# A last stage that stores and sums its rows in halves and spreads its products, with GpSimd making the low parts of the output weights

## The chip, the cores and the metric

The kernel runs on all eight cores of one Trainium2 chip as one program. Each core owns four of the 32 batches (OWN = 4). The metric is the device time of the slowest core, in microseconds; the kernel before took 1381.58 us, the median of three runs (1379.28 to 1386.8).

In the profile PE is TensorE (PEld its weight loads), DVE is VectorE, ACT is ScalarE, POOL is GpSimd and SP is SyncE, which issues the DMAs here. Every engine works through its own list of instructions in order and waits on semaphores.

## What is computed

Two layers follow each other on x and ctx of shape 32 x 128 x 1024. Layer 0 is a linear cross attention over all batches and a gated memory lookup; layer 1 is an attention with 32 query heads and 8 key heads, and a product with a matrix of signs. Cut to what the change touches, with LN for the normalisation over a row:

```python
probs = softmax(q @ k.T * HEAD_DIM ** -0.5)          # L1 attention, per head
o     = probs @ v                                     # heads side by side: 128 x 1024
x3    = x2 + o @ Wo                                   # output projection and residual
x4    = x3 + softplus(scale) * (LN(x3) @ sign)        # the last feed-forward, the output
```

A float32 product is made of three TensorE products of rounded parts: high by high, low by high and high by low, where the low part of a matrix is the matrix less its high part.

## The kernel before

The program has three blocks one after the other, called a, b and c here after the first letter of their tile names: `layer0_attention` (a, until about 1075 us of the span), `layer0_ffn_layer1_heads` (b) and `layer1_out_and_ffn` (c, from 1276 us). A block ends on all engines together, so no engine starts on block c before the last one has ended block b.

**Block b, last turn.** The heads of batch 3 are worked in steps s = 0 to 9, eight groups of four heads (g = 0 to 7). TensorE makes a group's scores (`score`), VectorE takes the maximum (`less_max`), ScalarE the exponential (`exp_scores`), VectorE inverts the sum (`invert_sum`), GpSimd normalises (line 1448, `b_prob`), TensorE turns the probabilities three steps later (`turn_probs`), ScalarE copies them (`copy_probT`), and `weigh_values` makes four groups' output at once. Into the same steps a table of numbers, `WO_SPLIT_AT`, puts the eight slices of the output weights Wo, which have come into `wo_raw` by DMA: ScalarE rounds slice n to its high part (`high_wo`, line 1702), VectorE subtracts it (`low_wo`, line 1892, into `wide_weights`), and TensorE uses both at the steps of `WO_USED_AT` in `project_out`, which is the output projection of batch 0. GpSimd also makes the low part of the heads' outputs of batches 0 and 1 behind groups 3 and 7 (`low_out`, line 1438). SyncE's last DMA of the block is the store of `b_o` of batch 3 to `o_scratch` (line 1401), and then SyncE waits until it, and all other stores of the block, have landed; this wait stands in front of the end of the block.

**Block c.** GpSimd first makes an identity matrix (`make_identity`, lines 99 and 101), for which TensorE waits ahead of its first product. Then for each batch: the output projection `out_proj` (two halves of 24 products; batch 0 has it already from block b), `add_o` on VectorE (line 2169 adds x2, lines 2173 and 2176 the statistics), `norm` on GpSimd (four small operations, lines 2066 to 2072), `c_h` on ScalarE (line 2154), eight transposes on TensorE (line 2110, into `t_wide`), the high part on ScalarE (`hT[0]`, line 2159), the low part on VectorE (`hT[1]`, line 2197), the product with the signs (two halves of 24 products into `s_wide`), and on VectorE one operation of 1024 columns that makes y (line 2203), which SyncE stores whole (line 2045). Beside it the sign matrix is split in eight slices at the start, high on ScalarE (line 2145) and low on VectorE (line 2181), and the heads' outputs of batches 2 and 3 come back from `o_scratch` (line 2031) and are split (`split_o`, lines 2133 and 2061). There are two buffers for x2, one pair `hT` and one `s_wide`. TensorE's own order in a step is, by the code:

```python
                for t in range(KT):
                    mm = nc.tensor.transpose(t_wide[:, t * P:(t + 1) * P], h[:, t * P:(t + 1) * P], ident[:, :])
                mm.then_inc(h_turned.sem, 1)
                if later is not None and i.index == 0:
                    out_proj(later, 0)
                if later is not None:
                    out_proj(later, 1)
                need(pe, hT_low, i, 1)
                need(pe, y_made, i.before(1), 1)
```

so the product with the signs of a batch follows the transposes of the same batch; in the last two steps `later` is None and nothing stands between them.

Of the kernel before, what the change touches and what calls it, by code (L numbers as in the profile page):

```python
# [23 lines left out]
P = 128  # L24
# [18 lines left out]
WO_SPLIT_AT = {4: (0,), 5: (1,), 6: (2,), 7: (3,), 8: (4, 5), 9: (6, 7)}  # L43
# [1198 lines left out]
def layer0_ffn_layer1_heads(nc, sems, w, f, wide_weights, next_raw, next_loaded, keep, rows, x1_dram, kv_dram, x2_dram, o_dram):  # L1242
# [6 lines left out]
    with ExitStack() as ctx:  # L1249
# [113 lines left out]
        def _(sp):  # L1363
# [46 lines left out]
            for p in range(2):  # L1410
                sp.wait_ge(x2_out.sems[p], 16 * (OWN // 2))
                sp.wait_ge(o_out.sems[p], 16 * (OWN // 2))

        @block.gpsimd
        def _(pool):
# [18 lines left out]

            def low_out(b):
# [172 lines left out]
        def _(act):  # L1608
# [102 lines left out]
            def turn(eng, before, i, qk, ffn, first):  # L1711
                for s in range(STEPS):
# [14 lines left out]
                    if i is not None and i.index == OWN - 1:  # L1727
                        for n in WO_SPLIT_AT.get(s, ()):
                            high_wo(n)
# [51 lines left out]
        def _(dve):  # L1781
# [108 lines left out]
            def low_wo(n):  # L1890
                dve.wait_ge(s_wq_high, KT + n + 1)
                nc.vector.tensor_tensor(wq[0][:, n], next_raw[0][:, n], f.wo_hi[:, n].bitcast(F32),
                                        ALU.subtract).then_inc(s_wq_low, 1)

# [3 lines left out]
            def turn(eng, before, i, qk, ffn, first):  # L1898
                for s in range(STEPS):
# [6 lines left out]
                    if i is not None and i.index == OWN - 1:  # L1906
                        for n in WO_SPLIT_AT.get(s, ()):
                            low_wo(n)
# [47 lines left out]
def layer1_out_and_ffn(nc, sems, w, f, wide_weights, weights_raw, weights_loaded, x2_dram, o_dram, out, y_out):  # L1956

    with ExitStack() as ctx:
# [21 lines left out]
        ident = sb("ident", [P, P])  # L1980
# [18 lines left out]
        s_ident, s_const = sem("ident_made"), sem("consts_made")  # L1999
        s_high, s_low = sem("weights_high"), sem("weights_low")  # L2000
        s_soft_dve, s_soft_act = sem("softplus_dve"), sem("softplus_act")
        o_in, x2_in = dma_signal("o_in"), dma_signal("x2_in")
# [8 lines left out]
        f_ready = signal("f_ready", 1)  # L2011
        y_made = signal("y_made", 1)
# [10 lines left out]
        def _(sp):  # L2023
            def load_x2(i):
                need(sp, y_made, i.before(2), 1)
                sp.dma_start(x2[i.odd][:, :], x2_dram[i.index]).then_inc(x2_in.sems[i.odd], 16)

            def load_o(i):

                need(sp, o_ready, i.before(3), 1)  # L2030
                sp.dma_start(o_raw[i.odd][:, :, :].rearrange("p t c -> p (t c)"), o_dram[i.index]).then_inc(o_in.sems[i.odd], 16)

            load_x2(Batch(0))
            sp.dma_start(soft[:, 0:1], w["L1_ffn_scale"].partition_broadcast(P)).then_inc(s_scale, 16)
            load_o(Batch(2))

            def fill(eng, i):
                load_x2(Batch(1))
                load_o(Batch(3))

            def step(eng, i, nxt):
                if nxt is not None and nxt.index < OWN - 1:
                    load_x2(nxt.after())
# [271 lines left out]
```

## Time and profile before

| what | us |
|---|---|
| median of three runs | 1381.58 |
| the profiled execution's own time | 1379.91 |
| its span on the slowest core, core 1 | 1378.1 |
| spans of the eight cores | 1369.2 to 1378.1 |
| PE busy over the span | 1280.6 (93%) |
| end of block b's last store issue to first DMA of block c | 1273.14 to 1276.27 |
| first to last product of block c on TensorE | 1277.26 to 1373.69 |

Times in the trace are counted from the span's start. A product of 512 columns starts 0.23 us after the one before it at the full clock and 0.43 us after it at half; the profile's duration of 0.39 us is longer than that since products overlap. "Idle before" in a row is the time that the engine waited, and the arrow names what ended the wait.

### The profile page before, as it was taken

What the parts mean: (1) busy time and instruction counts of PE and PEld (TensorE: products, weight loads), DVE (VectorE), ACT (ScalarE), POOL (GpSimd) and SP (SyncE); (2) the same over time, 40 slices, a digit from 0 to 9 for tenths busy, and PEclk for the clock granted to TensorE, in tenths of its full rate; (3) what the DMA queues carried; (4) which work ended last, traced back from release to release, by engine and by line L of the source; (5) the groups of instructions that cost most, each with busy time, mean ns of one, the idle gap of its engine ahead of it and who ended that gap; (6) DMA issues with size and microseconds to landing.
All of it is one profiled execution on the core that took longest, in us unless ns stands there. A gap on an engine that the chain in (4) does not pass through costs nothing. (4 is left out here: it accounts for less than half of the span.)

```text
span 1378.1 us, 19502 instructions; the slowest of 8 cores (1369.2 to 1378.1 us)
## 1 busy us (share of the span) xinstructions
PE 1280.6 (93%) x6442; PEld 958.5 (70%) x6442; DVE 1132.0 (82%) x1543; ACT 957.5 (69%) x1674; POOL 997.2 (72%) x770
## 2 busy tenths in 40 slices
PE   4899999999999999999999999999898488887897
PEld 2577777777777777777777777777676366654685
DVE  4989999999999999999999999999853578855512
ACT  4588788787887787887877887877763457765400
POOL 2589999999999999899999999998972233233300
PEclk8999999999999999999999999999999599988899
DMA  4756655554554456554554456545711500153101
GB/s 132 143 135 147 163 135 128 129 127 111 120 140 108 108 116 130 125 121 109 142 118 108 109 128 126 129 108 115 191 42 54 183 31 30 42 184 122 67 31 61
DMA packets 166184, 156.57 MB, mean 114 GB/s; under 512 B 11842, under 2 KB 145796, under 8 KB 164804
## 3 DMA queue, kind: packets, MB, share of 16 engines
q1 hardware_dynamic: 166084, 155.33, 46.1%
q8 instruction: 52, 0.85, 0.3%
q14 instruction: 48, 0.39, 0.1%
HBM read 78.74 MB, written 9.44 MB: 64 GB/s over the span
## 5 line engine op out<-in xcount | busy, mean ns | idle before, releaser
L675 POOL TENSOR_TENSOR a_q_T_lo<-a_q_T_raw,a_q_T_hi 128x512 fp32r<-128x512 f32 x256 | 329.0, 1285 | 53.5 <-ACT a_q_T_raw L988 53.5
L758 PE MATMUL a_qT_and_c<-a_k_expT,a_ctxT 128*128 128x512 f32 x512 | 265.4, 600 | 2.7 <-issue 2.7
L667 POOL TENSOR_TENSOR a_q_sm<-a_q_sm,a_q_inv 128x1024 f32<-128x1024 f32 x128 | 243.8, 1905 | 8.0 <-DVE a_q_inv L1152 8.0
L987 ACT CAST a_q_T_hi<-a_qT_and_c 128x512 fp32r<-128x512 f32 x256 | 150.1, 586 | 94.4 <-PE a_qT_and_c L766 91.7
L766 PEld LDWEIGHTS a_qT_and_c<-a_ident,a_q_sm 128*128 128x128 f32 x1024 | 125.4, 144 | 67.0 <-issue 57.8
L973 ACT ACTIVATE a_k_exp<-a_k_bank,a_k_neg 128x1024 f32<-128x1024 f32 x126 | 141.6, 1124 | 43.0 <-DVE a_k_neg L1128 43.0
L1128 DVE TENSOR_REDUCE a_k_neg<-a_k_bank 128x1 f32<-128x1024 f32 x126 | 150.3, 1193 | 21.1 <-PE a_k_bank L94 21.1
L1148 DVE TENSOR_REDUCE a_q_sum<-a_q_sm 128x16 f32<-128x1024 f32 x128 | 153.8, 1201 | 13.1 <-ACT a_q_sm L978 13.1
L1142 DVE TENSOR_TENSOR a_q_sm<-a_q_wide,a_q_neg 128x1024 f32<-128x1024 f32 x128 | 156.8, 1225 | 4.4
L1139 DVE TENSOR_REDUCE a_q_neg<-a_q_wide 128x16 f32<-128x1024 f32 x128 | 150.6, 1176 | 9.6 <-PE a_q_wide L94 9.6
L766 PE MATMUL a_qT_and_c<-a_ident,a_q_sm 128*128 128x128 f32 x1024 | 155.3, 274 | 2.0 <-ACT a_q_T_raw L988 2.0
L1134 DVE STREAM_TRANSPOSE a_k_blocks<-a_k_exp 128x1024 f32<-128x1024 f32 x128 | 154.8, 1227 | 0.2
L92 PE MATMUL a_k_bank<-a_ctx_hi,a_wkT_hi 128*128 128x512 f32 x252 | 130.7, 519 | 24.9 <-ACT a_k_exp L973 14.5
L988 ACT COPY a_q_T_raw<-a_qT_and_c 128x512 f32<-128x512 f32 x256 | 152.6, 596 | 0.0
L978 ACT ACTIVATE a_q_sm<-a_q_sm 128x1024 f32<-128x1024 f32 x128 | 136.7, 1068 | 4.1 <-DVE a_q_sm L1142 4.1
L92 PE MATMUL a_q_wide<-a_wqT_hi,a_xn_hl_hi 128*128 128x512 f32 x256 | 111.8, 437 | 0.5 <-DVE a_q_sm L1142 0.4
L758 PEld LDWEIGHTS a_qT_and_c<-a_k_expT,a_ctxT 128*128 128x128 f32 x512 | 89.1, 189 | 21.6 <-issue 8.6
L94 PE MATMUL a_k_bank<-a_ctx_hi,a_wkT_lo 128*128 128x512 f32 x252 | 101.2, 402 | 0.0
L94 PE MATMUL a_q_wide<-a_wqT_hi,a_xn_hl_lo 128*128 128x512 f32 x256 | 101.2, 395 | 0.0
L92 PE MATMUL a_o_bank<-a_q_T_hi,a_mix_hl_hi 128*128 128x512 f32 x256 | 100.2, 391 | 0.0
L93 PE MATMUL a_q_wide<-a_wqT_lo,a_xn_hl_hi 128*128 128x512 f32 x256 | 100.1, 391 | 0.0
L94 PE MATMUL a_o_bank<-a_q_T_hi,a_mix_hl_lo 128*128 128x512 f32 x256 | 100.0, 391 | 0.0
(289 smaller groups left out, 2920.8 us busy)
## 6 DMA issues: line engine op xcount, KB each, us to landing
a_k_expT<-a_k_blocks SPq DMA_DIRECT2D x512, 128.0 KB, 3.3
a_ctx_raw<-in_ctx_dram SPq DMA_DIRECT2D x32, 512.0 KB, 7.1
a_x<-in_x_dram SPq DMA_DIRECT2D x32, 512.0 KB, 6.4
a_ctxT<-in_ctx_T_dram SPq DMA_DIRECT2D x32, 512.0 KB, 5.4
b_wq_raw<-in_L_xattn_Wq_dram SPq DMA_DIRECT2D x8, 512.0 KB, 10.7
wo_raw<-in_L_xattn_Wo_dram SPq DMA_DIRECT2D x4, 1024.0 KB, 11.7
sign_raw<-in_L_ffn_sign_dram SPq DMA_DIRECT2D x4, 1024.0 KB, 12.2
x_scratch<-a_o SPq DMA_DIRECT2D x4, 512.0 KB, 2.6
```

Source lines behind the costliest of these rows:

```text
L92: nc.tensor.matmul(out, lhs[0], rhs[0], start=first, stop=False)
L94: return nc.tensor.matmul(out, lhs[1], rhs[0], start=False, stop=last)
L667: nc.gpsimd.tensor_tensor(sm, sm, q_inv[n % 2][:, :].unsqueeze(2).to_broadcast([P, 2 * H0, D0]), ALU.mult).then_inc(q_normed, 1)
L675: nc.gpsimd.tensor_tensor(lo, raw, hi.bitcast(F32), ALU.subtract).then_inc(q_low, 1)
L758: nc.tensor.matmul(c_bank[:, :], ctxT[i % 2][:, m], k_expT[i % 2][:, m], start=(m == 0), stop=(m == KT - 1)).then_inc(c_step, 1)
L766: mm = nc.tensor.transpose(qT_bank[:, t * P:(t + 1) * P], q_sm[s // 2 % NPAIR][:, at:at + P], ident[:, :])
L988: nc.scalar.copy(raw, qT_bank[:, :]).then_inc(q_stored, 1)
L1128: nc.vector.tensor_reduce(k_neg[:, t:t + 1], key_bank(i, t)[:, :], AX.X, ALU.max, negate=True).then_inc(k_maxed, 1)
L1134: nc.vector.transpose(k_blocks[i % 2][:, :, t], k_exp[t % NKE][:, :].rearrange("p (b n) -> p b n", n=QUAD)).then_inc(k_turned, 1)
L1139: nc.vector.tensor_reduce(q_neg[n % 2][:, :], qv, AX.X, ALU.max, negate=True).then_inc(q_maxed, 1)
L1142: nc.vector.tensor_tensor(q_sm[n % NPAIR][:, :].rearrange("p (h d) -> p h d", d=D0), qv, q_neg[n % 2][:, :].unsqueeze(2).to_broadcast([P, ...
L1148: nc.vector.tensor_reduce(q_sum[n % 2][:, :], q_sm[n % NPAIR][:, :].rearrange("p (h d) -> p h d", d=D0), AX.X, ALU.add).then_inc(q_summed, 1)
```

## The change

In block b the low parts of Wo move from VectorE to GpSimd: `low_wo` stands behind the normalisations of groups 2, 4, 5, 6 and 7 (`WO_LOW_BEHIND`), and ScalarE makes the high parts one step earlier (`WO_HIGH_AT`). The block ends without waiting for its stores; SyncE waits in block c, ahead of the load that reads what was stored. In block c the identity of block b is used again, all four x2 have their own buffer and are loaded at once, `hT` exists twice, TensorE's order is laid so that each batch's transposes stand between the two halves of the product of the batch before, VectorE adds batch 0 ahead of the sign's low parts, and y is made and stored in halves of 512 columns.

```diff
-WO_SPLIT_AT = {4: (0,), 5: (1,), 6: (2,), 7: (3,), 8: (4, 5), 9: (6, 7)}
+WO_HIGH_AT = {3: (0,), 4: (1,), 5: (2,), 6: (3,), 7: (4, 5), 8: (6, 7)}
+WO_LOW_BEHIND = {2: (0,), 4: (1,), 5: (2, 3), 6: (4, 5), 7: (6, 7)}
...
-            for p in range(2):
-                sp.wait_ge(x2_out.sems[p], 16 * (OWN // 2))
-                sp.wait_ge(o_out.sems[p], 16 * (OWN // 2))
+            f.x2_out, f.o_out = x2_out, o_out
...
+            def low_wo(n):
+                pool.wait_ge(s_wq_high, KT + n + 1)
+                nc.gpsimd.tensor_tensor(wq[0][:, n], next_raw[0][:, n], f.wo_hi[:, n].bitcast(F32),
+                                        ALU.subtract).then_inc(s_wq_low, 1)
...
                         if i.index == OWN - 1 and g in (3, 7):
                             low_out(g // 4)
+                        if i.index == OWN - 1:
+                            for n in WO_LOW_BEHIND.get(g, ()):
+                                low_wo(n)
...
-        ident = sb("ident", [P, P])
+        sb("ident_kept", [P, P])
+        ident = f.ident
...
-        x2 = [sb(f"x2_{p}", [P, DM]) for p in range(2)]
+        x2 = [sb(f"x2_{i}", [P, DM]) for i in range(OWN)]
...
-        hT = both("hT", [P, KT, P])
+        hT = [both(f"hT{p}", [P, KT, P]) for p in range(2)]
...
             load_x2(Batch(0))
+            load_o(Batch(2))
+            load_x2(Batch(1))
             sp.dma_start(soft[:, 0:1], w["L1_ffn_scale"].partition_broadcast(P)).then_inc(s_scale, 16)
-            load_o(Batch(2))
...
-            make_identity(nc, pool, ident, s_ident)
...
-            pe.wait_ge(s_ident, 2)
...
+            def sign_proj(i, half):
+                if half == 0:
+                    need(pe, hT_low, i, 1)
+                need(pe, y_made, i.before(1), half + 1)
...
+                mm.then_inc(f_ready.sem, 1)
...
+            def fill(eng, i):
+                out_proj(Batch(1), 0)
+                out_proj(Batch(1), 1)
+                turn_h(Batch(0))
+                out_proj(Batch(2), 0)
+
+            def step(eng, i, nxt):
+                sign_proj(i, 0)
+                if i.index == 0:
+                    out_proj(Batch(2), 1)
+                    turn_h(nxt)
+                elif i.index == 1:
+                    out_proj(Batch(3), 0)
+                    out_proj(Batch(3), 1)
+                    turn_h(nxt)
+                elif nxt is not None:
+                    turn_h(nxt)
+                sign_proj(i, 1)
...
+            def add_f(i, half):
+                cols = slice(half * HALF, (half + 1) * HALF)
+                need(dve, f_ready, i, half + 1)
+                if half == 0:
+                    need(dve, y_out, i.before(2), 2)
+                nc.vector.scalar_tensor_tensor(y[i.odd][:, cols], s_wide[:, cols], soft[:, 4:5], x3[i.index][:, cols],
+                                               ALU.mult, ALU.add).then_inc(y_made.sem, 1)
+
+            add_o(Batch(0))
             for n in range(KT):
                 dve.wait_ge(s_high, n + 1)
```

GpSimd's list for the heads of the last batch, up to the end of block b, before (the sixteen normalisations of the last two batches are its two `b_prob` rows of 12 and 4):

```order
L1448 TENSOR_TENSOR b_prob<-b_prob,b_s_inv 128x512 x12
L1438 TENSOR_TENSOR b_out_lo<-b_out_raw,b_out_hi 128x1024
L1448 TENSOR_TENSOR b_prob<-b_prob,b_s_inv 128x512 x4
L1438 TENSOR_TENSOR b_out_lo<-b_out_raw,b_out_hi 128x1024
L1249 UNCONDITIONAL_BRANCH
```

and the same place now:

```order
L1452 TENSOR_TENSOR b_prob<-b_prob,b_s_inv 128x512 x11
L1436 TENSOR_TENSOR wide_weights<-wo_raw,b_wo_hi 128x1024
L1452 TENSOR_TENSOR b_prob<-b_prob,b_s_inv 128x512
L1442 TENSOR_TENSOR b_out_lo<-b_out_raw,b_out_hi 128x1024
L1452 TENSOR_TENSOR b_prob<-b_prob,b_s_inv 128x512
L1436 TENSOR_TENSOR wide_weights<-wo_raw,b_wo_hi 128x1024
L1452 TENSOR_TENSOR b_prob<-b_prob,b_s_inv 128x512
L1436 TENSOR_TENSOR wide_weights<-wo_raw,b_wo_hi 128x1024 x2
L1452 TENSOR_TENSOR b_prob<-b_prob,b_s_inv 128x512
L1436 TENSOR_TENSOR wide_weights<-wo_raw,b_wo_hi 128x1024 x2
L1452 TENSOR_TENSOR b_prob<-b_prob,b_s_inv 128x512
L1442 TENSOR_TENSOR b_out_lo<-b_out_raw,b_out_hi 128x1024
```

Five of the eight normalisations now stand behind at least one subtraction of 1024 columns, and two more subtractions (slices 6 and 7) follow the last `b_out_lo`.

TensorE's list around the transposes of batch 3 in block c, before (row 3891 of its list):

```order
L93 MATMUL c_s_wide<-wide_weights1,c_hT_hi 128x512
L94 MATMUL c_s_wide<-c_sign_hi,c_hT_lo 128x512
L2110 MATMUL c_t_wide<-c_ident,c_h 128x128 x8
L92 MATMUL c_s_wide<-c_sign_hi,c_hT_hi 128x512
L93 MATMUL c_s_wide<-wide_weights1,c_hT_hi 128x512
```

and now (row 3867):

```order
L94 MATMUL c_s_wide<-wide_weights1,c_hT0_hi 128x512
L95 MATMUL c_s_wide<-c_sign_hi,c_hT0_lo 128x512
L2103 MATMUL c_t_wide<-b_ident,c_h 128x128 x8
L93 MATMUL c_s_wide<-c_sign_hi,c_hT0_hi 128x512
L94 MATMUL c_s_wide<-wide_weights1,c_hT0_hi 128x512
```

Before, the products behind the transposes read their result; now 24 products on `hT0`, which is batch 2, stand between the transposes of batch 3 and the first product that reads them.

## Rows read from the trace of the kernel before

**Rows 1.** Windows of block c, PE alone: stretch, length, busy (count), clock, DMA share, GB/s.

```profile
1277.20:1283.00 5.80, 5.74 (x14) 0.50 0.79 268
...
1294.60:1300.30 5.70, 5.69 (x18) 0.51 0.00 0
1343.00:1346.30 3.30, 0.94 (x10) 1.00 0.28 47
1357.60:1361.00 3.40, 1.04 (x9) 1.00 0.37 149
1361.00:1365.30 4.30, 4.30 (x13) 0.60 0.01 4
```

**Rows 2.** Waits in block c: who waited for whom, us in total, times, longest.

```profile
PE c_o_wide L92 <- POOL c_ident L101: 4.8, 1, 4.8
PE c_s_wide L92 <- DVE c_hT_lo L2197: 4.7, 2, 2.4
PE c_t_wide L2110 <- ACT c_h L2154: 3.4, 1, 3.4
```

**Rows 3.** Timeline where block b ends and c starts: start, length, engine, line.

```profile
1270.12 0.60 PE L1529 MATMUL b_turn<-b_ident,b_prob 128*128 128x128 f32 x4
...
1273.14 0.33 SPq L1401 DMA_DIRECT2D o_scratch<-b_o  x1
1276.27 0.34 SPq L2026 DMA_DIRECT2D c_x<-x_scratch  x1
...
1277.26 0.80 PE L92 MATMUL c_o_wide<-b_wo_hi,b_out_hi 128*128 128x512 f32 x1 [4.80 <-POOL c_ident L101]
```

**Rows 4.** DMA issues between 1273.0 and 1276.2: size, us from issue to landing.

```profile
o_scratch<-b_o SPq DMA_DIRECT2D x1, 512.0 KB, 2.6
```

**Rows 5.** Timelines of ACT, DVE and POOL in block b's last turn.

```profile
1241.10 0.59 ACT L1692 COPY b_probT<-b_turn 128x512 f32<-128x512 f32 x1 [1.19 <-PE b_turn L1529]
...
1260.68 3.18 DVE L1892 TENSOR_TENSOR wide_weights<-wo_raw,b_wo_hi 128x1024 fp32r<-128x1024 f32 x2
1264.91 3.43 DVE L1892 TENSOR_TENSOR wide_weights<-wo_raw,b_wo_hi 128x1024 fp32r<-128x1024 f32 x2 [1.06 <-ACT b_wo_hi L1702]
...
1260.85 1.93 POOL L1448 TENSOR_TENSOR b_prob<-b_prob,b_s_inv 128x512 f32<-128x512 f32 x1 [3.03 <-DVE b_s_inv L1888]
```

**Rows 6.** By line: lengths in ns, least, median and most.

```profile
L1702 ACT CAST b_wo_hi<-wo_raw x8: 1044/1055/1088, 1243.4 to 1264.8; 128x1024 fp32r<-128x1024 f32 x8
...
L1892 DVE TENSOR_TENSOR wide_weights<-wo_raw,b_wo_hi x8: 1195/1226/2294, 1244.6 to 1267.1; 128x1024 fp32r<-128x1024 f32 x8
...
L1438 POOL TENSOR_TENSOR b_out_lo<-b_out_raw,b_out_hi x2: 2374/2882/3390, 1242.8 to 1262.7; 128x1024 fp32r<-128x1024 f32 x2
...
L1448 POOL TENSOR_TENSOR b_prob<-b_prob,b_s_inv x32: 1038/1040/1929, 1131.7 to 1260.8; 128x512 f32<-128x512 f32 x32
```

**Rows 7.** Timelines of PE, DVE, POOL and ACT in block c up to batch 0's normalised row.

```profile
1290.78 0.39 PE L94 MATMUL c_o_wide<-b_wo_hi,b_out_lo 128*128 128x512 f32 x1
...
1280.78 1.22 DVE L2169 TENSOR_TENSOR c_x<-a_k_bank,c_x 128x1024 f32<-128x1024 f32 x1
...
1283.36 0.20 DVE L2176 BATCH_NORM_AGGREGATE c_ln_mv<-c_ln_stats 128x2 f32<-128x12 f32 x1
...
1285.24 6.16 DVE L2181 TENSOR_TENSOR wide_weights<-sign_raw,c_sign_hi 128x1024 fp32r<-128x1024 f32 x4 [0.59 <-ACT c_sign_hi L2145]
...
1286.88 1.17 POOL L2066 TENSOR_TENSOR c_ln<-c_ln_mv,c_consts 128x1 f32<-128x1 f32 x1
...
1290.40 1.06 POOL L2072 TENSOR_TENSOR c_ln<-c_ln 128x1 f32<-128x1 f32 x1
...
1293.33 1.23 ACT L2154 ACTIVATE c_h<-c_x,c_ln 128x1024 f32<-128x1024 f32 x1
```

**Rows 8.** DMA issue at 1276.27: size, us to landing.

```profile
c_x<-x_scratch SPq DMA_DIRECT2D x1, 512.0 KB, 4.1
```

**Rows 9.** Timeline of DVE: the last y, at once behind the last product.

```profile
1373.73 1.28 DVE L2203 SCALAR_TENSOR_TENSOR c_y<-c_s_wide,c_soft,c_x 128x1024 f32<-128x1024 f32 x1 [12.96 <-PE c_s_wide L94]
```

More of the change, by code:

```diff
@@ L2033, in _ @@
             load_x2(Batch(0))
+            load_o(Batch(2))
+            load_x2(Batch(1))
             sp.dma_start(soft[:, 0:1], w["L1_ffn_scale"].partition_broadcast(P)).then_inc(s_scale, 16)
[L2035 removed]
             def fill(eng, i):
[L2038 removed]
+                load_x2(Batch(2))
+                load_x2(Batch(3))
                 load_o(Batch(3))
             def step(eng, i, nxt):
[L2042 to L2045 removed]
+                for half in range(2):
+                    need(sp, y_made, i, half + 1)
+                    cols = slice(half * HALF, (half + 1) * HALF)
+                    sp.dma_start(out[i.index][:, cols], y[i.odd][:, cols]).then_inc(y_out.sems[i.odd], 16)
             schedule(fill, step)(sp)
             for p in range(2):
[L2049 removed]
+                sp.wait_ge(y_out.sems[p], 16 * OWN)
         @block.gpsimd
         def _(pool):
[L2053 removed]
             for n, value in enumerate((EPS, -0.5, -1.0)):
@@ L2097, in out_proj, with turn_h @@
                     mm.then_inc(o_ready.sem, 1)
-            def fill(eng, i):
-                out_proj(Batch(1), 0)
-                out_proj(Batch(1), 1)
-            def step(eng, i, nxt):
-                later = nxt.after() if nxt is not None and nxt.index < OWN - 1 else None
-                if later is not None and i.index > 0:
-                    out_proj(later, 0)
+            def turn_h(i):
                 need(pe, h_made, i, 1)
@@ L2111, in step @@
                 mm.then_inc(h_turned.sem, 1)
-                if later is not None and i.index == 0:
-                    out_proj(later, 0)
-                if later is not None:
-                    out_proj(later, 1)
-                need(pe, hT_low, i, 1)
-                need(pe, y_made, i.before(1), 1)
-                for half in range(2):
-                    cols = slice(half * HALF, (half + 1) * HALF)
-                    for t in range(KT):
-                        if i.index == 0 and half == 0:
-                            pe.wait_ge(s_low, t + 1)
-                        mm = product(nc, s_wide[:, cols], [m[:, t] for m in hT], [m[:, t, cols] for m in sign],
-                                     t == 0, t == KT - 1)
-                mm.then_inc(f_ready.sem, 1)
+            def sign_proj(i, half):
+                if half == 0:
+                    need(pe, hT_low, i, 1)
+                need(pe, y_made, i.before(1), half + 1)
+                cols = slice(half * HALF, (half + 1) * HALF)
+                for t in range(KT):
+                    if i.index == 0 and half == 0:
+                        pe.wait_ge(s_low, t + 1)
+                    mm = product(nc, s_wide[:, cols], [m[:, t] for m in hT[i.odd]], [m[:, t, cols] for m in sign],
+                                 t == 0, t == KT - 1)
+                mm.then_inc(f_ready.sem, 1)
+            def fill(eng, i):
[15 more added lines that the diff above has]
+                sign_proj(i, 1)
             schedule(fill, step)(pe)
```

105 lines of the change are left out of this document (55 added, 50 removed).

## The prediction

> **What bounds the kernel now.** I read the spans of the cores first: the eight lie between 1369.2 and 1378.1 us at nearly the same clock, so one core stands for all, and I take the slowest, core 1. Blocks a and most of b are the same program before and after, so I read only from 1240 us on. The windows of block c then show that TensorE is busy nearly all of it, with three gaps, and that it runs at the half level of its clock (1.2 GHz, granted 0.50 or 0.51) in three stretches, one at the start and two behind gaps [rows 1]. The list of waits names the gaps: the identity matrix, 4.8 us; the normalised row of batch 0, 3.4 us; and twice the low part of hT, 4.7 us in all [rows 2]. So block c is bound by TensorE's list and by these waits, and the end of b by VectorE's last two subtractions, which end at 1268.3 [rows 5], and what follows them. The timeline where the blocks meet shows SyncE issuing the store of b_o at 1273.14 and nothing more until 1276.27 [rows 3].
>
> **Block c, TensorE.** From its first product at 1277.26 [rows 3] to the end of its last at 1373.69, just ahead of the last y [rows 9], TensorE needs 96.4 us. The number of products does not change: 144 of out_proj, 192 of the signs, 32 transposes. Three things go. The two gaps of 2.4 us before the products of batches 2 and 3 (together 4.7) go, since 24 products of 0.23 us, 5.5 us, now stand between a batch's transposes and the first product that reads them, and all that ScalarE and VectorE do in that way is the 2.4 us [rows 2]. The gap of 3.4 us before the first transposes goes if h of batch 0 is there in time (below). And with the gaps the half-clock stretches behind them go: 5.7 us at 0.51 lost 2.8 us, and 4.3 us at 0.60 lost 1.7 us [rows 1]. I keep the first stretch, 5.8 us at 0.50 (2.9 us lost), since TensorE still comes from a pause between the blocks. Sum: 96.4 - 4.7 - 3.4 - 2.8 - 1.7 = 83.8 us. The gap at 1343 was not followed by a low clock, the one at 1357.6 was, so this term can come out 1 us either way.
>
> **Is h of batch 0 in time?** Counted from the block's first DMA issue, x2 of batch 0 lands at 4.1 us [rows 8]; VectorE, which now adds it ahead of the sign's low parts, needs from the add to the end of the statistics 2.8 us (1280.78 to 1283.56), GpSimd's four small operations 4.6 us (1286.88 to 1291.46), and ScalarE's c_h 1.2 us [rows 7]. With the handoffs that is 12.9 us. TensorE comes to the transposes after 48 products, which took it 13.7 us with the same slow stretch (1277.26 to 1291.0) [rows 3, 7], and it starts with the block. So the slack is 0.8 us, and thin. GpSimd's small operations took 4.6 us because VectorE was subtracting sign slices beside them, and it will be again. ScalarE is not later: eight casts and one split at the 1.05 us of a cast of this size [rows 6], and some 2 us of waiting for the DMA, come to 11.5 us. Behind the transposes VectorE has to end eight slices (the last four took 6.2 us beside GpSimd [rows 7], the first four 1.2 each, 11 us, from 7.0 on) and the low part of hT, at about 19.3, and TensorE wants it after another 6.5 us, at 20.2. I put 0.5 us for small stalls; the ends are 0 and 3.
>
> **Start and end of block c.** The identity goes, so TensorE starts with the block and not 1.0 us behind it (1277.26 against 1276.27). The end: from the last product's end at 1373.69 to the end of the span were 4.4 us, for y of 1024 columns, 1.28 us [rows 9], and a store of 512 KB that takes 2.6 us or more (the store of b_o of that size took 2.6 [rows 4]). Half of y is 0.64 us; for the store of 256 KB I have no row, its gain lies between nothing and half, 1.3, and I take 0.2 since nearly all of such a time is not transfer. So 3.6 us in place of 4.4.
>
> **Where block b ends.** The wait for the stores goes: the store of b_o was issued at 1273.14, landed 2.6 us later [rows 4], and the block's start came 0.5 us after that. Now the block ends 0.33 us (the issue) and 0.5 us behind the issue, at 0.9 in place of 3.1 us. The waits now stand ahead of SyncE's loads of block c; behind them are queued only the other loads, and the one that reads the last store comes last of all, so its 2.6 us lie beside TensorE's first 48 products. The other edit costs. GpSimd gets eight subtractions of 1024 columns that took VectorE 1.2 us each and, by the two of the same shape, takes 2.37 us for each when VectorE leaves it alone and 3.39 beside VectorE's subtractions [rows 6]. Its chain starts when ScalarE has the first high part, behind b_probT at 1241.69 and 1.06 us for the cast [rows 5, 6], at 1242.7; before, GpSimd had norm 3 done at about that time. From there it never waits: ten subtractions of 2.37 and five normalisations of 1.04 are 28.9 us, so slice 7 is ready at 1271.6, against 1268.3 now. Everything else of the turn (scores, exponentials, sums, and VectorE, which is set free) runs ahead of GpSimd and is hidden by it. TensorE then has a slice's six products (1.4 us at full clock, 2.6 at half), and from turn_probs to the store 3.0 us (1270.12 to 1273.14) [rows 3], some 0.5 more if part of it is at half clock. TensorE will have waited over 3 us before slice 6, and a pause of 3.4 us was followed by half clock [rows 1, 2], so I take the half clock: 1271.6 + 2.6 + 3.4 = 1277.6 for the store, between 1276.0 and 1278.8. Block c starts 0.9 behind it, at 1278.5.
>
> VectorE's subtractions of two SBUF operands are the only thing in the trace beside which GpSimd was slow: the median normalisation took 1.04 us, and the one of 1.93 lay beside such a subtraction [rows 5, 6]. The Trainium skill, SBUF — State Buffer, Who interferes with whom, says that VectorE and GpSimd share a port pair which a VectorE instruction with two SBUF inputs takes from a GpSimd instruction that reads SBUF, while one with at most one SBUF input does not contend. By it the 2.37 us holds for all ten, since VectorE's remaining work in that turn has one SBUF input at most; by the row beside VectorE alone it would be 3.39 us and 10 us more in the sum. It also says why moving the work away from VectorE could make it cheaper than the mean of the two rows, 2.88.
>
> **Sum.** 1278.5 + 0.5 + 83.8 + 3.6 = 1366.4 us of span, against 1378.1: 11.7 us less. On the profiled execution's own time of 1379.91 this is 1368.2; the median of the runs is 1.7 higher, and on it the forecast is 1381.58 - 11.7 = 1369.9 us.
>
> **Rivals.** *The fill is late again.* If h of batch 0 comes several us behind TensorE (from 0.8 us of lateness on it costs, in full from about 4), the 3.4 us gap and the 2.8 us of low clock behind it come back: 6.2 us, 1376.1. For it: five loads now go out together where there were three, and the x2 row took 4.1 us beside fewer. Against it: x2 of batch 0 is first in the queue. *GpSimd's subtractions at the contended price.* All ten at 3.39 us push block c 10.2 us later: 1380.1, no change. Against it speaks that VectorE has no such operation left there. *GpSimd slowed by as much as the one normalisation, on the other side.* 1.93 over 1.04 is a factor of 1.86; at it a subtraction takes 4.4 us and a normalisation 1.93, 24.8 us more in the chain, and all of it moves block c: 1394.7, slower. The point from which it decides is 3.54 us for a subtraction, where the 11.7 us are used up. It would need a partner on the port that the turn does not have. *A faster clock.* If TensorE keeps the full clock at the end of b and at c's start, 2.1 and 2.9 us come back, but it then comes to h of batch 0 before it is ready and gives 1.8 of it back: 3.2 us less, 1366.7.
>
> **Chances.** The forecast with the faster clock beside it 0.76 (0.64 and 0.12), the late fill 0.10, the contended price 0.09, the slower case 0.05. The range holds the forecast's bounds (the full clock, no stall and a store worth 1.3 below it; 3 us of stall and 2.7 of the clock and of GpSimd above it) and reaches to the late fill: 1364 to 1377. A measurement of this kernel can tell about 0.5% from no change, 6.9 us, so faster means under 1374.7. The late fill falls on both sides of this, the contended price within it: faster 0.80, same 0.14, slower 0.06.
>
> **What would show it.** In the profile of the changed kernel: GpSimd's lines for wide_weights at 2.4 us each and no idle time between 1243 and 1271; the store of b_o at about 1277.6 and the first DMA of c 0.9 us behind it; no wait of TensorE for c_hT_lo and none over 1 us for c_h; one half-clock stretch in c; 84 us from first to last product. The prediction is wrong where GpSimd's subtractions take over 3 us, where the blocks' meeting still costs 3 us without the store's landing, or where TensorE waits in c for a load or a split that I took as hidden.

## The result and the profile after

The changed kernel took 1367.43 us, the median of four runs (1365.5 to 1367.82), against 1383.19 us for the kernel before beside it (four runs, 1379.28 to 1386.8). The ratio is 0.9884 with a 95% interval of 0.9853 to 0.9914: 15.8 us less by the medians. The profiled execution took 1367.82 us, with a span of 1366.0 us on its slowest core, core 2. The forecast was 1369.9 (and 1366.4 for the span), and the measured time lies inside the range. The fall itself, forecast as 11.7 us, came out as 15.8 here and as 11.3 in a later comparison (`e10_after_again`, 1368.46 against 1379.78), since the median of the kernel before moves by some 3 us between comparisons. In the one execution of `e5_whole_y` two cores were granted a lower clock, which lengthens its time, so its intervals below are those of the other six.

The total is close; its terms are less so. The table lays the prediction's sum beside core 2 and beside the other cores. It starts at a mark that the change does not touch, the third normalisation of batch 3 (`b_prob`), at 1239.16 us on core 1 before and at 1236.65 us on core 2 after. That mark lies anywhere between 1229 and 1244 us, from core to core and run to run of all kernels here, so only intervals counted from it compare well.

| interval, us | before, core 1 | predicted | after, core 2 | after, all cores |
|---|---|---|---|---|
| third normalisation to the last store of `b_o` | 34.0 | 38.4 | 37.0 | 36.3 to 37.2 |
| store to first DMA of block c | 3.1 | 0.9 | 0.7 | 0.7 |
| first DMA to start of last `c_y` | 97.5 | 84.3 | 88.4 | 83.4 or 83.5 on five cores; 84.4, 86.9, 88.4 |
| start of last `c_y` to the end | 4.4 | 3.6 | 3.2 | 3.2 to 3.3 |
| sum | 138.9 | 127.2 | 129.3 | 124.3 to 129.3 |

**GpSimd's chain.** Its timeline in the last turn of block b (columns as in [rows 5]) starts with the wait for ScalarE's first high part; the end of block b stands behind it:

```profile
1236.65 1.04 POOL L1452 TENSOR_TENSOR b_prob<-b_prob,b_s_inv 128x512 f32<-128x512 f32 x1 [0.35 <-DVE b_s_inv L1895]
1240.18 2.37 POOL L1436 TENSOR_TENSOR wide_weights<-wo_raw,b_wo_hi 128x1024 fp32r<-128x1024 f32 x1 [2.49 <-ACT b_wo_hi L1709]
1242.50 1.04 POOL L1452 TENSOR_TENSOR b_prob<-b_prob,b_s_inv 128x512 f32<-128x512 f32 x1
...
1261.49 2.35 POOL L1442 TENSOR_TENSOR b_out_lo<-b_out_raw,b_out_hi 128x1024 fp32r<-128x1024 f32 x1
1263.80 4.66 POOL L1436 TENSOR_TENSOR wide_weights<-wo_raw,b_wo_hi 128x1024 fp32r<-128x1024 f32 x2
1274.38 0.17 POOL L2057 MEMSET c_consts<- 128x1 f32 x3 [5.93 <-POOLq L1250]
```

From 1240.18 to 1268.46 there is no idle time: ten subtractions and five normalisations in 28.3 us, no subtraction slower than 2.39. TensorE's timeline (same columns) shows what follows slices 6 and 7, and SyncE's the meeting of the blocks, which answers to [rows 3]:

```profile
1266.19 0.57 PE L93 MATMUL a_k_bank<-b_wo_hi,b_out_hi 128*128 128x512 f32 x1 [3.95 <-POOL wide_weights L1436]
...
1269.12 0.63 PE L94 MATMUL a_k_bank<-wide_weights,b_out_hi 128*128 128x512 f32 x1
...
1269.94 0.40 PE L93 MATMUL a_k_bank<-b_wo_hi,b_out_hi 128*128 128x512 f32 x1
...
1270.63 0.60 PE L1536 MATMUL b_turn<-b_ident,b_prob 128*128 128x128 f32 x4
...
1274.42 0.47 PE L93 MATMUL c_o_wide<-b_wo_hi,b_out_hi 128*128 128x512 f32 x1 [1.45 <-PEq L1250]
```

```profile
1273.65 0.33 SPq L1402 DMA_DIRECT2D o_scratch<-b_o  x1
1274.38 0.33 SPq L2026 DMA_DIRECT2D c_x<-x_scratch  x1
```

Slice 6 finds TensorE after 3.95 us of waiting, and its products run at the half level (0.63 us as the profile writes them) until 1269.9. Then the clock is back, so only part of slice 7 is slow. (On cores 0, 3 and 7 the low clock lasts longer, some 6 us.)

**Block c.** The waits of TensorE, which answer to [rows 2], and its windows, which answer to [rows 1] (stretch, length, busy (count), clock, DMA share, GB/s):

```profile
PE c_t_wide L2103 <- ACT c_h L2154: 3.7, 1, 3.7
PE c_o_wide L93 <- PEq L1250: 1.5, 1, 1.5
PE a_k_bank L93 <- POOL b_out_lo L2063: 0.9, 1, 0.9
```

```profile
1274.40:1285.30 10.90, 10.88 (x48) 1.00 0.87 289
1285.30:1289.20 3.90, 0.27 (x2) 1.00 0.37 137
1289.20:1294.80 5.60, 4.65 (x16) 0.61 0.00 0
1294.80:1300.00 5.20, 5.20 (x19) 0.77 0.00 0
1300.00:1320.00 20.00, 20.00 (x93) 1.00 0.07 27
```

No wait for `c_hT_lo` is left, and from 1300 us on TensorE is busy without a gap at the full clock. But block c begins at full clock, the 48 products of batch 1 are through by 1285.3, and TensorE waits 3.7 us for `c_h`, with a half-clock stretch behind. The timelines of VectorE, GpSimd and ScalarE say why `c_h` comes then (they answer to [rows 7]):

```profile
1280.56 1.23 DVE L2186 TENSOR_TENSOR c_x<-a_k_bank,c_x 128x1024 f32<-128x1024 f32 x1 [29.43 <-DMA c_x<-x_scratch]
...
1283.15 0.20 DVE L2193 BATCH_NORM_AGGREGATE c_ln_mv<-c_ln_stats 128x2 f32<-128x12 f32 x1
...
1283.27 11.27 DVE L2213 TENSOR_TENSOR wide_weights<-sign_raw,c_sign_hi 128x1024 fp32r<-128x1024 f32 x8
```

```profile
1283.51 0.98 POOL L2068 TENSOR_TENSOR c_ln<-c_ln_mv,c_consts 128x1 f32<-128x1 f32 x1 [8.96 <-DVE c_ln_mv L2193]
1284.57 1.42 POOL L2070 TENSOR_TENSOR c_ln<-c_ln,c_consts 128x1 f32<-128x1 f32 x1
...
1286.84 1.06 POOL L2074 TENSOR_TENSOR c_ln<-c_ln 128x1 f32<-128x1 f32 x1
1287.86 3.34 POOL L2063 TENSOR_TENSOR b_out_lo<-b_out_raw,b_out_hi 128x1024 fp32r<-128x1024 f32 x1
1298.72 0.19 POOL L2068 TENSOR_TENSOR c_ln<-c_ln_mv,c_consts 128x1 f32<-128x1 f32 x1 [7.52 <-DVE c_ln_mv L2193]
1298.99 0.55 POOL L2070 TENSOR_TENSOR c_ln<-c_ln,c_consts 128x1 f32<-128x1 f32 x1
```

```profile
1287.94 1.24 ACT L2154 ACTIVATE c_h<-c_x,c_ln 128x1024 f32<-128x1024 f32 x1 [1.27 <-POOL c_ln L2074]
```

x2 is there for VectorE 6.2 us behind the first DMA (before it had landed at 4.1 [rows 8]). Then GpSimd's four small operations last from 1283.51 to 1287.90, beside VectorE's subtractions, where the same four take 1.4 us for batch 1 (from 1298.72). x2 is not late everywhere: VectorE's add starts 3.9 to 4.1 us behind the first DMA on five cores and at 4.9, 5.9 and 6.2 on three, the same three whose block c is longer than 83.5 us. The transfers themselves are slow there. The windows behind the first DMA show it, first core 2, then the same stretch on core 0, where x2 is in time (columns as above):

```profile
1275.90:1277.40 1.50, 1.50 (x8) 1.00 0.65 44
1277.55:1279.05 1.50, 1.50 (x5) 0.50 0.93 311
```

Core 2 moves 44 GB/s in these 1.5 us and core 0 311.

**The end.** The last y (it answers to [rows 9]) and the last stores by DMA issue (it answers to [rows 4]: size, us to landing):

```profile
1362.80 0.75 DVE L2206 SCALAR_TENSOR_TENSOR c_y<-c_s_wide,c_soft,c_x 128x512 f32<-128x512 f32 x1 [4.75 <-PE c_s_wide L95]
```

```profile
out_dram<-c_y SPq DMA_DIRECT2D x2, 256.0 KB, 2.0
```

### The profile page after: what moved, and what is told of

Its sections match the earlier page's. It is cut to its first block and busy times, and to the rows that moved or that the text cites. A ratio compares the mean times of both kernels' runs of the same rounds, so it can differ in the third digit from the quotient of the medians.

```text
span 1366.0 us, 19506 instructions; the slowest of 8 cores (1354.5 to 1366.0 us)
## 1 busy us (share of the span) xinstructions
PE 1275.5 (93%) x6442; PEld 954.3 (70%) x6442; DVE 1122.0 (82%) x1539; ACT 955.8 (70%) x1674; POOL 1013.1 (74%) x776
## 5 line engine op out<-in xcount | busy, mean ns | idle before, releaser
L676 POOL TENSOR_TENSOR a_q_T_lo<-a_q_T_raw,a_q_T_hi 128x512 fp32r<-128x512 f32 x256 | 328.8, 1284 | 54.2 <-ACT a_q_T_raw L989 54.1
L759 PEld LDWEIGHTS a_qT_and_c<-a_k_expT,a_ctxT 128*128 128x128 f32 x512 | 89.3, 190 | 22.0 <-issue 8.8
L94 PE MATMUL a_k_bank<-a_ctx_lo,a_wkT_hi 128*128 128x512 f32 x252 | 100.3, 398 | 0.0
```

The source lines that it names most:

```text
L94: nc.tensor.matmul(out, lhs[0], rhs[1], start=False, stop=False)
L676: nc.gpsimd.tensor_tensor(lo, raw, hi.bitcast(F32), ALU.subtract).then_inc(q_low, 1)
L759: nc.tensor.matmul(c_bank[:, :], ctxT[i % 2][:, m], k_expT[i % 2][:, m], start=(m == 0), stop=(m == KT - 1)).then_inc(c_step, 1)
```

## The experiments

All of them are read by the intervals of the table on every core, since the place of the third normalisation moves the total by several us. Three smaller edits of the change (the kept identity, the four buffers for x2, VectorE's add ahead of the sign's low parts) were in no run undone alone.

**The move to GpSimd alone.** This is the kernel before with `WO_HIGH_AT`, `WO_LOW_BEHIND` and GpSimd's `low_wo`, and nothing else of the change.

```diff
+            def low_wo(n):
+                pool.wait_ge(s_wq_high, KT + n + 1)
+                nc.gpsimd.tensor_tensor(wq[0][:, n], next_raw[0][:, n], f.wo_hi[:, n].bitcast(F32),
+                                        ALU.subtract).then_inc(s_wq_low, 1)
```

> The kernel before with only one part of the change: low parts of Wo on GpSimd behind the normalisations, high parts a step earlier; block c and the wait for the stores as before. Theory: norm 2 to the store 36.3 to 37.2 us (3 us more), store to block c 3.1 us, block c 97.5 us, so 1386 against 1383 for the kernel before. Rival (the move is free or a gain): 1383 or less, 33 to 34 us.

Measured: 1384.75 us, ratio to before 1.0021 (1.0011 to 1.0031). The third normalisation to the store takes 36.2 to 37.2 us on the eight cores, against 33.2 to 34.0 before; the meeting of the blocks and block c keep 3.1 to 3.2 and 97.4 to 98.1. By line (least, median and most in ns, then first and last start):

```profile
L1438 POOL TENSOR_TENSOR wide_weights<-wo_raw,b_wo_hi x8: 2332/2369/2382, 1242.9 to 1268.8; 128x1024 fp32r<-128x1024 f32 x8
```

So this part of the change is a loss of some 3 us, and all of it reaches the end: the kernel before took 1381.93 us in this comparison.

**The low parts back on VectorE.** The changed kernel with only that undone; the high parts too come a step later again.

```diff
-WO_HIGH_AT = {3: (0,), 4: (1,), 5: (2,), 6: (3,), 7: (4, 5), 8: (6, 7)}
-WO_LOW_BEHIND = {2: (0,), 4: (1,), 5: (2, 3), 6: (4, 5), 7: (6, 7)}
+WO_SPLIT_AT = {4: (0,), 5: (1,), 6: (2,), 7: (3,), 8: (4, 5), 9: (6, 7)}
```

> The changed kernel with the low (and high) parts of Wo put back where they were: on VectorE, at the steps of the old table. Measured so far, from GpSimd's third normalisation of the last batch (norm 2) to the store of b_o: 33.2 to 34.0 us before, 36.3 to 37.2 us after. Theory (GpSimd's chain of ten subtractions ends block b and costs 3 us): 33.2 to 34.0 us again, the store to the first DMA of block c stays at 0.7 us, block c stays at 83.4 us on most cores, time about 3 us below the changed kernel's 1367.4: 1364.5. Rival (freeing VectorE is what lets the turn run, GpSimd pays for itself): the store comes no earlier or later than 37 us behind norm 2, time 1367 or more.

Measured: 1368.96 us, ratio 0.9903 (0.9887 to 0.992). The interval to the store is 33.2 or 33.3 on every core, 3 to 4 us less than in the changed kernel, as the theory says, but the time did not follow. In the profiled execution the third normalisation lay as late as 1244.3 us on the slowest core, 5 us later than on any core shown of before, and x2 was late on all cores (add 4.5 to 5.8 us behind the first DMA, block c 84.0 to 86.7). From the third normalisation to the end it is 121.2 to 124.0 us on the eight cores, against 124.3 to 129.3 in the changed kernel, so the gain is there behind the mark, and the late mark hides it. The forecast of the total missed; the forecast of the interval held.

**The waits for the stores back at the end of block b.**

```diff
+            for p in range(2):
+                sp.wait_ge(x2_out.sems[p], 16 * (OWN // 2))
+                sp.wait_ge(o_out.sems[p], 16 * (OWN // 2))
```

> The changed kernel with SyncE's waits for all stores put back at the end of block b. Theory: the store of b_o to the first DMA of block c is 3.1 us again in place of 0.7, which costs 2.4 us; and since TensorE then pauses about 4 us before block c and not 1.5, block c starts at half clock for some 5.7 us, up to 2.8 us more, of which the wait for c_h hides about 1.5: about 3.5 us more than the changed kernel in all, 1371. Rival (the shorter pause has nothing to do with the clock): full clock at the start of block c, 2.4 us more, 1369.8.

Measured: 1368.73 us in one run. SyncE's timeline on the slowest core:

```profile
1275.68 0.33 SPq L1402 DMA_DIRECT2D o_scratch<-b_o  x1
1279.07 0.33 SPq L2029 DMA_DIRECT2D c_x<-x_scratch  x1
```

From store to block c it is 3.1 to 3.4 us on all cores, 2.4 more than without the waits. Block c keeps 82.9 to 84.6. All eight cores start it at the half level; on core 1 TensorE's clock is 0.60 from 1278.3 to 1284.0, and that core still needs 83.3: the 48 products are slower, and `c_h` is then no longer waited for. The low clock at the start of c costs nothing, since there the block waits for `c_h` anyway. So the theory was right on the 2.4 us and on the half clock, and missed in giving the clock a price of over 1 us; the time, forecast as 1371, is some 1.3 us over the changed kernel's, with one run behind it.

**Spread and halves, each undone.** First the transposes of the next batch behind both halves of the product with the signs, for each batch:

```diff
                 sign_proj(i, 0)
...
-                    turn_h(nxt)
...
                 sign_proj(i, 1)
+                if nxt is not None:
+                    turn_h(nxt)
```

> The changed kernel with TensorE's transposes of a batch behind both halves of the product of the batch before, so that the products that read them follow at once. Theory (spreading removes the wait for ScalarE and VectorE, 2.4 us a batch in the kernel before): three waits for c_hT_lo of 2.4 us or more come back, some behind VectorE's half of y (0.75 us longer), and half clock behind one or two of them: block c 7 to 12 us longer than 83.4. Rival (the wait was there for want of buffers and goes with two hT): no wait for c_hT_lo, 83 to 84 us.

Measured: 1381.73 us in one run. The waits of TensorE on the slowest core:

```profile
PE c_s_wide L93 <- DVE c_hT_lo L2196: 7.1, 3, 2.4
PE a_k_bank L93 <- POOL wide_weights L1436: 4.4, 2, 3.9
PE c_t_wide L2103 <- ACT c_h L2152: 3.5, 1, 3.5
```

Block c takes 93.0 to 96.1 us on the six cores where the add starts within 5.6 us, and 99.7 and 99.9 on the two where x2 is late. The gap of 2.4 us comes back three times, once more than before the change; a lower clock follows only some of them (on core 2 one of three, with a mean of 0.86 from 1330 to 1342). Undoing the spread costs some 10 to 13 us, as the theory had it but for its upper end (7 to 12).

Then y summed and stored whole:

```diff
-                for half in range(2):
-                    need(sp, y_made, i, half + 1)
-                    cols = slice(half * HALF, (half + 1) * HALF)
-                    sp.dma_start(out[i.index][:, cols], y[i.odd][:, cols]).then_inc(y_out.sems[i.odd], 16)
+                need(sp, y_made, i, 1)
+                sp.dma_start(out[i.index], y[i.odd][:, :]).then_inc(y_out.sems[i.odd], 16)
```

> The changed kernel with y made and stored whole again (1024 columns behind both halves of the product). Theory: from the start of the last y to the end of the span 4.4 us, as in the kernel before, in place of 3.3; and since the first product of batch n+1 must then wait for all of y of batch n, which was made while TensorE went from one batch to the next, three waits of up to 1.4 us: block c from the first DMA to the last y up to 4 us longer than 83.4. Rival (only the tail counts, TensorE has other work at each batch's end): 83.4 us, only 1.1 us in all.

Measured: 1383.43 us in one run. TensorE's waits on core 0:

```profile
PE c_s_wide L93 <- DVE c_y L2206: 4.4, 3, 1.5
PE c_t_wide L2101 <- ACT c_h L2152: 2.2, 1, 2.2
```

Block c takes 88.7 to 89.3 us on five cores (92.0 on one with a late x2) and its tail 4.4 us. The halves are worth 5.3 us inside block c, more than the 4 us at most of the theory, and 1.1 us behind it. Inside, the next batch's product follows at once on the one `s_wide` and would wait for all of y; with halves it waits for 512 columns that are long read.

**The late x2.** The loads of x2 of batches 2 and 3 are put behind the load of `b_out_raw` of batch 3, so that less goes out at the start of block c.

```diff
+                load_o(Batch(3))
                 load_x2(Batch(2))
                 load_x2(Batch(3))
-                load_o(Batch(3))
```

> The changed kernel with the loads of x2 of batches 2 and 3 issued behind the load of o of batch 3, so that four and not six loads go out at block c's start. In the changed kernel VectorE's first add came 3.9 to 4.1 us behind the block's first DMA on five cores and 4.9, 5.9 and 6.2 on three, whose block c was 84.4, 86.9 and 88.4 us long in place of 83.4. Theory (the late landings come from the queue that the block's own loads make): the add within 4.5 us on all cores and block c 83.4 us on all, the slowest core up to 3 us earlier. Rival (the landings are late because other cores load at that time, whatever this core has issued): two or three cores with 5 to 6 us again.

Measured: 1369.43 us, ratio 0.993 (0.9857 to 1.0004). The add starts at 3.9 to 4.2 us on six cores, but at 4.6 and 5.2 on two; block c takes 83.4 to 84.7. That is one core fewer than the three of the changed kernel, in one execution each, and the interval is too wide to tell the time from that of the changed kernel. The theory's 4.5 us on all cores was missed on two. With the next experiment's split added:

> The version with the low parts shared (slices 0 and 1 on GpSimd, 2 to 7 on VectorE behind its last inversion) and the late loads of x2 together. Theory: the store 31.5 to 32.5 us behind norm 2 as in the shared version alone, block c 83.4 us on all cores: 1360 to 1362. Rival (the loads don't matter): 1362.7 as the shared version alone.

Measured: 1362.86 us, ratio 0.9875 (0.9846 to 0.9905). The add starts at 3.9 to 4.1 us on five cores and at 4.7, 4.8 and 5.7 on three, and the core at 5.7 takes 88.0 us for block c. So the loads of x2 of batches 2 and 3 do not explain the late x2 (the rival), and the forecast of 83.4 us on all cores missed. The interval to the store is the split's own, 28.5 to 31.2 us.

**A split of the low parts between the two engines.** GpSimd makes slices 0 and 1, while VectorE still has its maxima and sums to make; VectorE makes slices 2 to 7 at once behind its last inversion, when it has nothing else.

```diff
-WO_LOW_BEHIND = {2: (0,), 4: (1,), 5: (2, 3), 6: (4, 5), 7: (6, 7)}
+WO_LOW_BEHIND = {2: (0,), 4: (1,)}
+WO_LOW_AT = {8: (2, 3, 4, 5), 9: (6, 7)}
```

> The changed kernel with slices 0 and 1 of the low parts on GpSimd as now and slices 2 to 7 on VectorE, behind its last inversion. Theory (the two engines take turns on operations of two operands in SBUF, each at its own price): from 14.3 us behind norm 2, six subtractions of 1.2 us, three normalisations of 1.04 and one b_out_lo of 2.4 us, 12.7 us in all, so the last slice is ready 27 to 28 us behind norm 2 and the store comes 31 to 32 us behind it in place of 37: 5 us less, 1362. Rival (side by side each operation gets longer and nothing is won, as 3.39 and 2.0 us beside each other in the kernel before): last slice at 31, store at 36 us or more, 1367.

Measured: 1362.71 us, ratio 0.987 (0.9853 to 0.9886). The interval to the store is 28.5 to 31.2 us, 6.8 us less in the mean of the cores than with all eight on GpSimd and 3.5 less than before the change. So it ends earlier than the 31 to 32 us of the theory; the figure of 31.5 to 32.5 us that the expectations of the next comparison and of `e8_split_and_late_x2` name for it is too long. VectorE's timeline, GpSimd's and SyncE's on the slowest core:

```profile
1252.81 9.91 DVE L1900 TENSOR_TENSOR wide_weights<-wo_raw,b_wo_hi 128x1024 fp32r<-128x1024 f32 x6
```

```profile
1236.86 1.04 POOL L1453 TENSOR_TENSOR b_prob<-b_prob,b_s_inv 128x512 f32<-128x512 f32 x1 [0.35 <-DVE b_s_inv L1896]
...
1252.97 1.93 POOL L1453 TENSOR_TENSOR b_prob<-b_prob,b_s_inv 128x512 f32<-128x512 f32 x1 [1.58 <-DVE b_s_inv L1896]
1254.87 3.37 POOL L1443 TENSOR_TENSOR b_out_lo<-b_out_raw,b_out_hi 128x1024 fp32r<-128x1024 f32 x1
```

```profile
1267.96 0.33 SPq L1403 DMA_DIRECT2D o_scratch<-b_o  x1
```

The row at 1236.86 is the third normalisation, so it is 31.1 us to the store on this core. Both engines pay for working side by side (VectorE 1.65 us for a subtraction in the mean and not 1.2, GpSimd 1.93 and 3.37 and not 1.04 and 2.37), and the split still ends 6 us earlier. It was run again beside the changed kernel, in one comparison:

> The changed kernel itself beside the other two of this comparison: 1366 to 1369, ratio to before 0.988 to 0.991, 36.3 to 37.2 us from the third normalisation of the last batch to the last store of b_o.

> e4_split_lows again, beside the changed kernel in one comparison: 31.5 to 33 us from the third normalisation to the last store, 4 to 5 us shorter than in the changed kernel on every core. If the whole gain reaches the end the time is 4 to 5 us under e10_after_again (theory, 1362 to 1364); if core-to-core spread hides it, under 2 us (rival).

Measured: the changed kernel 1368.46 us (ratio 0.991, 0.9896 to 0.9923), the split 1362.48 (0.9871, 0.9855 to 0.9887). The intervals to the store are 36.3 to 37.3 and 28.5 to 31.2, in the mean of the cores 6.6 us apart, more than the 4 to 5 us expected. Of this 6.0 us show in the times, and block c is as long in the mean (84.8 and 84.9), so nearly the whole gain reaches the end. In this execution of the changed kernel TensorE waits for `c_h` on all eight cores, by 1.4 to 3.6 us.

**The normalisation of batch 0 first.** On top of the split, three moves in block c: VectorE waits for GpSimd's four small operations before it starts on the sign's low parts, ScalarE makes `c_h` ahead of its casts 6 and 7, and VectorE makes the low part of hT ahead of low parts 6 and 7.

```diff
+                if n == 6:
+                    norm_h(Batch(0))
                 nc.scalar.copy(sign[0][:, n], weights_raw[1][:, n]).then_inc(s_high, 1)
...
             add_o(Batch(0))
+            need(dve, ln_rs, Batch(0), 4)
             for n in range(KT):
+                if n == 6:
+                    low_hT(Batch(0))
                 dve.wait_ge(s_high, n + 1)
```

> The split of e4_split_lows, and in block c the normalisation of batch 0 goes ahead of the other work: VectorE waits for it before the sign's low parts, ScalarE makes c_h ahead of its casts 6 and 7, and VectorE makes the low part of hT ahead of low parts 6 and 7. Theory (the rest of the late fill is x2's landing, made worse by GpSimd's four small operations running beside VectorE's subtractions): the four operations take 1.4 us as in later batches instead of 4.4, c_h starts 8.4 to 9.4 us behind the block's first DMA where x2 is in time and under 11 where it is late, no core waits for c_h by over 0.3 us, and all eight cores have 82.5 to 83.9 us from the first DMA to the start of the last y. Time 1 to 3 us under e4_split_lows in the same comparison. Rival (the fill's length on the late cores comes from something else than c_h): the late cores keep 85 to 88 us. Second rival: VectorE's eight low parts, now begun 1.4 us later, become the bound and TensorE waits for c_sign low parts or hT_lo; all cores at 84 to 86.

Measured: 1358.72 us, ratio 0.9836 (0.9823 to 0.985), in the same comparison as the last two: 3.8 us under the split, more than the 1 to 3 us expected, and 9.7 under the changed kernel. The three moves were made together, and no run tells what each is worth. GpSimd's timeline on the slowest core, which has a late x2 (the add starts at 6.1 us):

```profile
1278.85 0.19 POOL L2077 TENSOR_TENSOR c_ln<-c_ln_mv,c_consts 128x1 f32<-128x1 f32 x1 [8.84 <-DVE c_ln_mv L2203]
1279.12 0.55 POOL L2079 TENSOR_TENSOR c_ln<-c_ln,c_consts 128x1 f32<-128x1 f32 x1
...
1280.16 2.37 POOL L2072 TENSOR_TENSOR b_out_lo<-b_out_raw,b_out_hi 128x1024 fp32r<-128x1024 f32 x1
```

and TensorE's waits there:

```profile
PE c_s_wide L94 <- DVE c_hT_lo L2208: 1.8, 1, 1.8
PE c_o_wide L94 <- PEq L1251: 1.5, 1, 1.5
PE c_t_wide L2112 <- ACT c_h L2163: 1.1, 1, 1.1
```

`c_h` starts 8.3 to 8.7 us behind the first DMA on five cores, 10.0 on one (there ScalarE has two casts to end first) and 11.0 on the two with a late x2, where it was 11.3 to 13.6. Block c takes 81.8 to 82.3 us on six cores and 83.6 and 84.0 on the two. So the rival that the length of the late cores has another source falls: 2.2 us of lateness now cost 2 us and not 5, since the pause is short and no low clock follows it (the window from 1284 to 1290 has clock 1.00). The second rival is partly there: TensorE now waits 0.6 to 1.8 us for the low part of hT on seven cores. The theory's "no wait for `c_h` by over 0.3 us" missed on the two late cores, at 1.1 us.

## Why the prediction came out right, and where it did not

**Block c on TensorE, 83.8 us, plus 0.5 for stalls.** Five cores show 83.4 or 83.5 where the sum had 84.3, and the parts named for it hold: no wait for `c_hT_lo`, no low clock after 1300 us, the products themselves no faster. `e6_no_spread` shows that the spread does it, and that its worth against whole-product order is larger (10 to 13 us) than the 6.4 us that the prediction's two gaps and one slow stretch came to. The halves of y were costed only at the tail. `e5_whole_y` shows that inside block c they are a condition of the spread, worth 5.3 us: without them about half of what the spread gains would be given back, most of it to a wait for `c_y`. The sum did not suffer, since both are in the change, but that cover was not named.

**The start of block c and h of batch 0.** Here the prediction missed. It kept a half-clock stretch at the start that loses 2.9 us; on core 2 and four others the clock is full there from the first product on, on cores 0, 3 and 7 it is at half for 3 us, which loses 1.5. And it expected no wait for `c_h` over 1 us; core 2 waits 3.7. The step "the slack is 0.8 us" took x2 at 4.1 us for every core, and TensorE at half clock. On the three cores that start at half clock it holds: x2 is in time and TensorE does not wait for `c_h`. With full clock TensorE reaches the transposes 10.9 us after its first product and not 13.7, and then waits even where x2 is in time (1.5 us on cores 1 and 5, 1.5 or 1.6 on such cores of `e10_after_again`). That is the prediction's faster-clock rival for those cores, and its late-fill rival for the late ones: in the profiled run two of the eight, the slowest among them, with an add 2 us late. Worked out for core 2: 83.8 less 2.9 for the clock, plus 3.7 and 0.9 of waits, plus 3.4 lost at clock 0.61 and 0.77 over 5.6 and 5.2 us, is 88.9, against 88.3 from first to last product (1274.42 to 1362.76). The same reckoning without a long wait gives the 83.4: what the faster clock brings is given back at `c_h`. The rival's price was summed wrongly too: by the prediction's own terms the full clock brings 1.2 + 0.4 us at the end of b and not 2.1, and 2.9 less the slack of 0.8, 2.1 and not 1.8, is given back, so 2.4 us less and not 3.2.

**The price of GpSimd's subtraction, 2.37 us for all.** This step held: 2.34 to 2.39 us each, ten and five operations in 28.3 us where 28.9 were forecast, and a chain without idle time. The contended price and the slowed GpSimd fall. The normalisations, which VectorE's subtractions had doubled in one case [rows 5], took 1.04 throughout.

**The end of block b.** The mechanism was right and its size too large: 1.4 us less than forecast. The chain gave 0.6 of it, the products of slice 7 took 2.2 us behind its low part and not 2.6, since the clock came back in their middle (0.4), and from `turn_probs` to the store it was 3.0 as before and not 3.4 (0.4). Undone alone or done alone, the move to GpSimd costs 3 us, as the sum had it by sign. Block to block took 0.7 us for 0.9, and `e3_wait_for_stores` gives the 2.4 us back.

**The tail, 3.6 us.** The mis-sized term is the store: 256 KB land in 2.0 us against 2.6 for 512 KB [rows 4], so the store gains 0.6 and not 0.2, while half of y takes 0.75 us and not 0.64. The reason given for 0.2, that nearly all of such a time is not transfer, does not fit these two rows. Measured: 3.2.

**The total.** The slowest core came out at 1366.0 against 1366.4 because terms cancel: block c 4.1 us longer on that core, the end of b 1.4 and the rest 0.6 shorter, and a third normalisation 2.5 us earlier than the one the sum was made on. The last is spread between executions and no merit of the forecast. The result falls where the prediction had put most of its chances: faster, well outside 0.5%. As for what bounds the kernel now, `e9_norm_first` and `e4_split_lows` show that 9.7 us were still in the two places of this study, the end of block b and the fill of block c.

What stays open is why x2 lands up to 2 us later on some cores: over 5 us behind the first DMA on one to four cores of every profiled execution (on core 4 of the kernel before too, add at 5.1). It is not the loads of batches 2 and 3 that the change put beside it: with them moved away one core of eight is still over 5 us in each of the two runs. It is not the store of `b_o` alone, which now lands beside it: in `e3_wait_for_stores` it has landed, and two cores are at 5.1 and 5.2. The loads of o of batch 2 and x2 of batch 1, which follow at once, were in no run moved away. Traffic of the other cores is a guess; no run here tests it.

## What to carry to other kernels

Before a task is moved to a slower engine because that engine has idle time, add up that engine's whole chain to the point where the task is used; here the idle time was early, the need late, and eight subtractions at 2.4 us outran the room. Give each engine the slices that fall into its own free time, and keep a slow engine's tiny operations on the critical path free of a neighbour that slows them, by letting the neighbour wait 1.4 us. An order that spreads products pays in full only where the result buffer is freed in pieces (half of it was lost otherwise here), and a forecast should name such a pair of edits as one.

## What the runs showed of the hardware that was not expected

**Who starts first waits for nobody.** In the kernel with the normalisation first, GpSimd's subtraction of 1024 columns started at 1280.16, just ahead of VectorE's at 1280.24. GpSimd's took its usual 2.37 us, and VectorE's first took 3.37 where the others took 1.21 (its timeline there by line, duration in ns):

```profile
L2226 DVE TENSOR_TENSOR wide_weights<-sign_raw,c_sign_hi x1: 3372/3372/3372, 1280.2 to 1280.2; 128x1024 fp32r<-128x1024 f32 x1
```

On seven cores of this execution GpSimd was ahead by 0.08 or 0.09 us and took 2.37 to 2.42; on core 3 it started 0.06 us behind VectorE (1277.06 against 1277.00) and took 3.43. In the changed kernel GpSimd's started in the middle of VectorE's row and took 3.34 us, and one of VectorE's again took 3.37. So a meeting costs VectorE 2.2 us, and GpSimd 1.0 where it comes second and nothing where it comes first. The Trainium skill, SBUF — State Buffer, Who interferes with whom, says that the shared port pair is an exclusive lock and that the order of issue decides who blocks; these rows agree. Tiny operations suffer most: four of one column took 4.4 us in place of 1.4.

**The clock after a short pause was not the same on every core.** After 1.5 us without work at the start of block c it was full on five cores and at half for 3 us on cores 0, 3 and 7 of the same execution, the three on which the low clock behind slice 6 had lasted longest; after 4.8 us, before the change, it was at half [rows 1]; and behind the 3.95 us before slice 6 it was at half for 3.7 us. The last was expected, the first was not.
